# Shared feed-forward tiles inside the attention loop, and routed tiles gathered by a table of tokens

## The chip, the core and the metric

One core of a Trainium2 chip runs the whole program. The metric is device time in microseconds, the median of several executions. Of a core, these engines matter: TensorE (PE, with its weight loads PEld), VectorE (DVE), ScalarE (ACT), GpSimd (POOL) and SyncE (SP), which only issues DMAs. Each engine runs its own list of instructions strictly in order, and they meet through semaphores: an instruction that waits holds back all that stands behind it on its engine.

## What is computed

One transformer block over 2 x 2048 tokens of 256 values. `x` is normalised and modulated to `h`; sliding-window attention (16 heads of 16, each query sees the last 128 keys) is added to `x`; the new `x` is normalised and modulated again, and a feed-forward of one shared expert and one of eight routed experts (the one with the greatest logit) is added.

```python
h = _layernorm(x, axis=-1) * (1 + ca) + sa
x = x + ga * _L0_attn_ref(h, L0_attn_Wq, L0_attn_Wk, L0_attn_Wv, L0_attn_Wo)
h = _layernorm(x, axis=-1) * (1 + cb) + sb
# geglu(x, w1, w2, w3) = gelu(x @ w1) * (x @ w2) @ w3, with 256 -> 1024 -> 256
# feed-forward: geglu with the shared weights, plus geglu with those of expert argmax(h @ Wg)
x = x + gb * _L0_ffn_ref(h, ...)
```

## The kernel before

All matrix products that need it are made of three passes over operands split into a high part (fp32r) and a rest: low x high, high x low, high x high (`products`, L479). A chunk is 128 tokens, a tile 256; there are 32 chunks and 16 tiles of all tokens.

The program runs in stages. `setup` (L118) and `project` (L247) make queries, keys and values and store them in DRAM. `attend` (L507) goes over the 32 chunks, each in four steps of four heads (`QUADS`), in a software pipeline that each engine's function writes out: PE makes scores two to three steps ahead, DVE joins the two windows and takes row maxima, ACT takes the exponentials (L688), PE transposes them, ACT and DVE split them (L712, L729, L758), POOL masks the older window (L627), PE weighs the values (L915 to L920). Once per chunk come the division, the output projection, the add to `x`, the second layernorm (POOL, L637 to L662), the transposition of `h` and the logits. `h` goes to DRAM; `x` stays in SBUF (`g.x`). `chunks` (L544) runs most of the chunks in two hardware loops (`LOOPED`, L55) and writes out the others.

`route` (L1002) then finds for every token its expert (L1061 to L1068) and its place in an order sorted by expert, each expert's part rounded up to whole tiles, while the shared weights are split. `experts` (L1143) runs tiles: first the 16 shared ones, whose rows are scattered meanwhile by POOL to sorted arrays (`h_sorted`, and `x_sorted` with the shared result added, L1239), then the routed ones, expert by expert. There are 36 tiles here, 20 of them routed. A tile is, on PE, eight pieces of gate and up (12 matmuls of 256 columns each, L483 to L485), the transposition of the next tile's `h` (L1376) and eight pieces of the way down (6 matmuls each, L1404 to L1406). On ACT a piece is a Gelu (L1296) and a rounding copy `a_hi` (L1291), on DVE a product (L1326) and a rest `a_lo` (L1320). Four PSUM buffers hold gate and up. In a routed tile SP loads the sorted rows of `h` for the next tile once PE has transposed this one's (L1127), and those of `x` once POOL has scattered the last result (L1218); POOL scatters results to `out` (L1239) and, in an expert's first tile, asks for the weights of the expert after the next (L1135), which ACT (L1304) and DVE (L1333) split a piece at a time.

## Time and profile before

| | us |
|---|---|
| median of 3 runs | 1137.8 (1137.71 to 1142.28) |
| the profiled execution, its time | 1138.7 |
| its span, first to last instruction | 1136.9 |

| engine | busy us | share |
|---|---|---|
| PE | 1041.9 | 92% |
| DVE | 777.0 | 68% |
| ACT | 634.2 | 56% |
| POOL | 518.2 | 46% |

Busy time is an average over stages with different limits, so it has to be read by stage. A busy PE counts matmuls up to their modelled ends, which overlap the next ones. Idle time of an engine is put down to what ended it. In a timeline, an "x" after a line counts merged instructions, and brackets give the idle time before and its releaser. Line numbers are those of the kernel before.

### The profile page before, as it was taken

The page shows a single profiled execution, that of the slowest core. Times are in us where ns is not written, and L with a number is a line of the kernel's source. Part 1 is how long each engine was busy: PE and PEld are TensorE (multiplying, and loading weights), DVE is VectorE, ACT ScalarE, POOL GpSimd, SP SyncE. Part 2 cuts the span into 40 slices and gives each one's busy share as a digit, 9 for nine tenths or more (in the row PEclk, how much of TensorE's full clock was granted, in tenths as well). Part 3 has the DMA queues.
Part 4 walks back from the last instruction along what each step waited for, and adds up shares of the span by engine and source line. Part 5 has one row for each costly group of instructions (what it writes and reads, how often), then busy time and mean ns, then how long its engine had stood idle before and what let it go on. Part 6 is the DMA issues. An engine that isn't in the chain of part 4 may idle for free.

```text
span 1136.9 us, 32417 instructions
## 1 busy us (share of the span) xinstructions
PE 1041.9 (92%) x10824; PEld 959.3 (84%) x10825; DVE 777.0 (68%) x1833; ACT 634.2 (56%) x1638; POOL 518.2 (46%) x1186
## 2 busy tenths in 40 slices
PE   5997889999999999628999999999999999999995
PEld 5886577777777777518999999999999999999995
DVE  5995698898888898475454454446676677576653
ACT  4664678888788888425343343335354455355432
POOL 5663268788787888752332233232213223122101
PEclk9998899999999999859999999999999999999998
DMA  6998996676666767803411111111414432342110
GB/s 188 315 315 294 347 329 198 195 210 192 191 196 198 206 194 228 261 26 146 157 46 46 46 56 37 46 56 39 149 57 155 151 133 82 145 140 73 44 52 28
DMA packets 153314, 169.51 MB, mean 149 GB/s; under 512 B 9632, under 2 KB 142752, under 8 KB 153248
## 3 DMA queue, kind: packets, MB, share of 16 engines
q1 hardware_dynamic: 141728, 129.83, 37.6%
q0 software_dynamic: 11520, 38.84, 9.2%
q8 instruction: 36, 0.59, 0.2%
q14 instruction: 30, 0.25, 0.1%
HBM read 113.56 MB, written 55.08 MB: 148 GB/s over the span
## 4 chain that ended last, share of the span: by engine, by line
PE 52%; DVE 1%; DMA 1%; issue 0%; POOL 0%; ACT 0%; POOLq 0%; DVEq 0%
PE gu_ps L485 11%; PE gu_ps L483 11%; PE gu_ps L484 11%; PE y_ps L1404 6%; PE y_ps L1405 6%; PE y_ps L1406 6%; PE e_h_ps L1376 1%; DMA w_raw<-in_W 1%; DVE w_lo L1333 1%; DVE a_lo L1320 0%; POOL out_dram L1239 0%; POOL w_raw L1135 0%; DVE a L1326 0%; ACT w_hi L1304 0%; DVE gated_y L1355 0%
## 5 line engine op out<-in xcount | busy, mean ns | idle before, releaser
L483 PE MATMUL gu_ps<-e_h_hi,w_lo 128*128 128x256 f32 x1152 | 320.2, 278 | 4.9 <-DVE a L1326 3.0
L485 PE MATMUL gu_ps<-e_h_hi,w_hi 128*128 128x256 f32 x1152 | 319.4, 277 | 0.0
L484 PE MATMUL gu_ps<-e_h_lo,w_hi 128*128 128x256 f32 x1152 | 319.2, 277 | 0.0
L115 POOL TENSOR_TENSOR scrap<-scrap 128x1 f32<-128x1 f32 x339 | 71.5, 212 | 512.8 <-DVE x_rows L1362 354.2
L1296 ACT ACTIVATE gelu<-gu_ps 128x256 f32<-128x256 f32 x288 | 110.0, 382 | 323.4 <-PE gu_ps L485 323.4
L483 PEld LDWEIGHTS gu_ps<-e_h_hi,w_lo 128*128 128x128 f32 x1152 | 216.8, 188 | 6.2 <-DVE a L1326 3.2
L1326 DVE TENSOR_TENSOR a<-gelu,gu_ps 128x256 f32<-128x256 f32 x288 | 120.7, 419 | 146.2 <-ACT gelu L1296 144.8
L484 PEld LDWEIGHTS gu_ps<-e_h_lo,w_hi 128*128 128x128 f32 x1152 | 217.0, 188 | 0.0
L485 PEld LDWEIGHTS gu_ps<-e_h_hi,w_hi 128*128 128x128 f32 x1152 | 216.9, 188 | 0.0
L1404 PE MATMUL y_ps<-w_hi,a_lo 128*128 128x256 f32 x576 | 162.8, 283 | 0.5 <-DVE a_lo L1320 0.5
L1405 PE MATMUL y_ps<-w_lo,a_hi 128*128 128x256 f32 x576 | 159.4, 277 | 0.0
L1406 PE MATMUL y_ps<-w_hi,a_hi 128*128 128x256 f32 x576 | 159.3, 277 | 0.0
L688 ACT ACTIVATE probs<-s_ps,neg_max 128x128 f32<-128x128 f32 x512 | 146.7, 381 | 19.3 <-DVE neg_max L753 18.2
L627 POOL TENSOR_SCALAR_AFFINE_SELECT pt_prev<-pt 128x1024 f16<-128x1024 f16 x128 | 140.1, 1095 | 0.0
L1291 ACT ACTIVATE a_hi<-a 128x256 fp32r<-128x256 f32 x288 | 119.0, 413 | 13.5 <-DVE a L1326 10.4
L1320 DVE TENSOR_TENSOR a_lo<-a,a_hi 128x256 fp32r<-128x256 f32 x288 | 121.0, 420 | 4.2 <-ACT a_hi L1291 0.8
L1404 PEld LDWEIGHTS y_ps<-w_hi,a_lo 128*128 128x128 f32 x576 | 108.2, 188 | 0.9 <-DVE a_lo L1320 0.9
L1406 PEld LDWEIGHTS y_ps<-w_hi,a_hi 128*128 128x128 f32 x576 | 108.3, 188 | 0.0
L1405 PEld LDWEIGHTS y_ps<-w_lo,a_hi 128*128 128x128 f32 x576 | 108.3, 188 | 0.0
L915 PE MATMUL o_ps<-v_win,pt 128*128 128x49 bf16 x512 | 81.7, 184 | 22.1 <-DVE inverse_sums L767 19.3
L748 DVE COPY_PREDICATED s_ps<-pick,s_ps 128x512 f32<-128x512 uint32 x128 | 87.5, 683 | 10.7 <-PE s_ps L874 10.7
L753 DVE TENSOR_REDUCE neg_max<-s_ps 128x4 f32<-128x512 f32 x128 | 88.5, 691 | 4.4
(204 smaller groups left out, 2663.8 us busy)
## 6 DMA issues: line engine op xcount, KB each, us to landing
k_stack<-qk_scratch SPq DMA_DIRECT2D x128, 256.0 KB, 3.7
w_raw<-in_W POOLq DMA_DIRECT2D x24, 1024.0 KB, 7.4
qk_scratch<-qk_hilo SPq DMA_DIRECT2D x16, 1024.0 KB, 4.7
q_stack<-qk_scratch SPq DMA_DIRECT2D x128, 128.0 KB, 3.5
v_win<-v_scratch SPq DMA_DIRECT2D x32, 400.0 KB, 5.0
x_sorted_scratch<-zeros SPq DMA_DIRECT2D x2, 3225.0 KB, 15.8
v_scratch<-v_rows SPq DMA_DIRECT2D x16, 400.0 KB, 2.9
h_sorted_scratch<-zeros SPq DMA_DIRECT2D x2, 3200.0 KB, 13.7
```

What stands on the lines that cost most here:

```text
L483: nc.tensor.matmul(out, l_lo, r_hi, start=(i == 0), stop=False)
L484: nc.tensor.matmul(out, l_hi, r_lo, start=False, stop=False)
L485: last = nc.tensor.matmul(out, l_hi, r_hi, start=False, stop=(i == n - 1))
L627: nc.gpsimd.affine_select(out=pt_prev[:, slot].rearrange("p s h t -> p (s h) t"), in_=pt[:, slot].rearrange("p s h t -> p (s h) t"), compa ...
L688: ins = nc.scalar.activation(probs[:, slot, i], quad(p)[:, i, 1], ACT.Exp, bias=neg_max[:, slot, i:i + 1])
L1291: nc.scalar.activation(a_hi[:, j], a[:, j % 3], ACT.Copy).then_inc(s["a_hi_done"], 1)
L1296: nc.scalar.activation(gelu[:, j % 2], gu_ps[:, j % 4, 0:TILE], ACT.Gelu).then_inc(s["gelu_done"], 1)
L1320: nc.vector.tensor_tensor(a_lo[:, j], a[:, j % 3], a_hi[:, j].bitcast(F32), ALU.subtract).then_inc(s["a_ready"], 1)
L1326: nc.vector.tensor_tensor(a[:, j % 3], gelu[:, j % 2], gu_ps[:, j % 4, TILE:2 * TILE], ALU.mult).then_inc(s["mul_done"], 1)
L1404: nc.tensor.matmul(out, a_lo[:, k, cols], w_hi, start=(k == 0), stop=False)
L1405: nc.tensor.matmul(out, a_hi[:, k, cols], w_lo, start=False, stop=False)
L1406: ins = nc.tensor.matmul(out, a_hi[:, k, cols], w_hi, start=False, stop=(k == KF - 1))
```

## The change

The shared tiles leave `experts` and run inside `attend`. Its steps are numbered through (`steps`, k = 0 to 151) and all written out; the hardware loops go. Tile i's piece j runs in step 20 + 8 i + j (`tile_step`), so tile work lies in steps 20 to 147 and the scores and exponentials in steps up to 127. A step's scores are now two halves in three PSUM banks, the transposed probabilities have one bank instead of two, gate and up one instead of four. The second layernorm's `h` goes, besides to DRAM, straight from PSUM into the shared tile's operands (`s_h_hi`, `s_h_lo`). The shared weights are loaded at chunk 0 and split at steps 8 to 18 (`SPLIT_AT`), those of expert 0 at the end of attention (`SPLIT_NEXT`).

`route` goes. After chunks 7, 15, 23, 27 and 31 (`ROUTED`) DVE and PE choose the experts and count, and POOL scatters the tokens' numbers into a DRAM table with room for 4096 tokens per expert. `x` with the shared result is stored to `x_mid` in the tokens' own order. `experts` has routed tiles only: SP loads a tile's 256 numbers from the table, POOL gathers rows of `h` and `x` by them and scatters results to `out` by them. The tokens' numbers also say which batch's gate applies (`late`).

The core of the diff (scalar's, vector's, tensor's and sync's part of `attend`, then sync's and pool's part of `experts`):

```diff
-LOOPED = ((3, 15), (19, 28))
+HALVES = 2 * QUADS * CHUNKS
+FIRST_TILE = 5 * QUADS
+LAST_CHUNK = CHUNKS + 5
+ROUTED = ((0, 8), (8, 16), (16, 24), (24, 28), (28, 32))
+SPLIT_AT = tuple(2 * QUADS + n for n in (0, 1, 3, 4, 6, 7, 9, 10))
+SPLIT_NEXT = tuple(35 * QUADS + n for n in range(8))
...
+    def steps():
+
+
+        for k in range(QUADS * (LAST_CHUNK + 1)):
+            yield (k, *divmod(k, QUADS))
+
+    def tile_step(k):
+
+
+        return divmod(k - FIRST_TILE, KF) if 0 <= k - FIRST_TILE < KF * STEPS else (None, None)
...
+            if c == 0:
+                sp.wait_ge(wo_ready, 1)
+                sp.wait_ge(s["rows_done"], 4)
+                load_weights(sp, g.raw, dram["w1s"], dram["w2s"], dram["w3s"], g.shared_in)
...
+            if c == CHUNKS + 1:
+                sp.wait_ge(s["scored"], HALVES)
+                load_weights(sp, g.raw_next, *(dram[n][0] for n in ("W1", "W2", "W3")), g.next_in)
...
+            i, odd = divmod(c - 7, 2)
+            if 0 <= i < STEPS and odd == 0:
+                sp.wait_ge(s["xs_ready"], i + 1)
+                sp.dma_start(dram["x_mid"][i * TILE:(i + 1) * TILE, :].rearrange("(s p) d -> p s d", p=P),
+                             g.x[:, i * SUB:(i + 1) * SUB, :]).then_inc(s["x_mid_out"], 16)
...
+        def scatter_tokens(c):
+
+            nc.gpsimd.indirect_dma_start(
+                out=dram["table"][:, :], out_offset=bass.IndirectOffsetOnAxis(ap=g.slots[:, c:c + 1], axis=0),
+                in_=g.number[:, c:c + 1], in_offset=None).then_inc(s["scattered"], 16)
...
+        for k, c, p in steps():
+            i, j = tile_step(k)
+            f = k - FIRST_TILE
+            if live(k + 1):
+                exps(2 * k + 2)
+            if p == 0 and inside(c, 2):
+                act.wait_ge(s["att_transposed"], c - 1)
+                nc.scalar.activation(att_t[:].rearrange("p k t -> p (k t)"), rows_ps[:, 0:D],
+                                     ACT.Copy).then_inc(s["att_t_ready"], 1)
+            if p == 1 and inside(c):
+                act.wait_ge(v_in[c % RING], 16 * (c // RING + 1))
+                at_least(act, s["pv_done"], QUADS * (c - RING + 1))
+                nc.scalar.activation(v_minus[:, c % RING], v_win[:, c % RING, 1], ACT.Copy, scale=-1.0
+                                     ).then_inc(s["v_minus_ready"], 1)
+            if live(k):
+                act.wait_ge(s["p_transposed"], k + 1)
+                at_least(act, s["pv_done"], k - 2)
+                nc.scalar.activation(flat(pt[:, k % RING, 0]), pt_ps[:], ACT.Copy).then_inc(s["hi_done"], 1)
+            if live(k + 1):
+                exps(2 * k + 3)
+            if p == 0 and inside(c, 3):
+                act.wait_ge(s["rstd_ready"], c - 2)
+                at_least(act, s["h_ready"], c - 3)
+                nc.scalar.activation(xn[:], g.x[:, c - 3, :], ACT.Identity,
+                                     bias=minus_mean[:], scale=rstd[:]).then_inc(s["xn_ready"], 1)
+            if i is not None:
+                act.wait_ge(s["gu_done"], f + 1)
+                at_least(act, s["mul_done"], f - 1)
+                nc.scalar.activation(g.gelu[:, f % 2], gu_ps[:, 0:TILE], ACT.Gelu).then_inc(s["gelu_done"], 1)
+            if p == 2 and inside(c, 3):
+                tile, part = divmod(c - 3, SUB)
+                act.wait_ge(s["h_transposed"], c - 2)
+                at_least(act, s["h_parts_ready"], c - 3)
+                nc.scalar.activation(h_t[:].rearrange("p k t -> p (k t)"), rows_ps[:, 0:D], ACT.Copy)
+                at_least(act, s["gu_done"], KF * (tile - 1))
+                nc.scalar.activation(g.s_h_hi[:, tile % 2, :, part * P:(part + 1) * P],
+                                     rows_ps[:, 0:D].rearrange("p (k t) -> p k t", k=KD),
+                                     ACT.Copy).then_inc(s["h_t_ready"], 1)
+            if live(k) and k % 2:
+                act.wait_ge(s["rest_left"], k // 2 + 1)
+                nc.scalar.activation(flat(pt[:, k % RING, 1]), pt_ps[:], ACT.Copy).then_inc(s["odd_lo_done"], 1)
+            if i is not None:
+                act.wait_ge(s["mul_done"], f + 1)
+                at_least(act, s["y_step"], f - KF + 1)
+                nc.scalar.activation(g.a_hi[:, j], g.a[:, f % 3], ACT.Copy).then_inc(s["a_hi_done"], 1)
+            if k in SPLIT_AT:
+                n = SPLIT_AT.index(k)
+                if n == 0:
+                    act.wait_ge(g.shared_in, 48)
+                    act.wait_ge(s["stores_landed"], 1)
+                nc.scalar.activation(g.w_hi[0][:, pieces(n)], g.raw[:, pieces(n)], ACT.Copy
+                                     ).then_inc(s["hi_split"], 1)
...
+        def product(f):
+            dve.wait_ge(s["gelu_done"], f + 1)
+            at_least(dve, s["a_ready"], f - 2)
+            nc.vector.tensor_tensor(g.a[:, f % 3], g.gelu[:, f % 2], gu_ps[:, TILE:2 * TILE],
+                                    ALU.mult).then_inc(s["mul_done"], 1)
+
+        def add_shared(i):
+            dve.wait_ge(s["y_step"], KF * (i + 1))
+            at_least(dve, s["xs_ready"], i)
+            at = i // (STEPS // B)
+            nc.vector.tensor_tensor(g.gated[:], y_ps[:].rearrange("p (s d) -> p s d", s=SUB),
+                                    g.gate_b[:, at:at + 1, :].broadcast_to([P, SUB, D]), ALU.mult
+                                    ).then_inc(s["y_used"], 1)
+            dve.wait_ge(s["y_used"], i + 1)
+            x = g.x[:, i * SUB:(i + 1) * SUB, :]
+            nc.vector.tensor_tensor(x, x, g.gated[:], ALU.add).then_inc(s["xs_ready"], 1)
...
+        def gate_and_up(i, j):
+
+            if j == 0:
+                pe.wait_ge(s["h_parts_ready"], SUB * (i + 1))
+                if i == 0:
+                    pe.wait_ge(s["lo_split"], PIECES)
+                    pe.wait_ge(p_sems["qk_split"], STEPS + 2)
+            at_least(pe, s["mul_done"], KF * i + j)
+            cols = slice(j * P, (j + 1) * P)
+            for which in range(2):
+                products(nc, gu_ps[:, which * TILE:(which + 1) * TILE],
+                         [(*weights(g, 0, which, kd, cols, F), g.s_h_hi[:, i % 2, kd], g.s_h_lo[:, i % 2, kd])
+                          for kd in range(KD)], s["gu_done"] if which else None)
...
+        for k, c, p in steps():
+            i, j = tile_step(k)
+            f = k - FIRST_TILE
+            if live(k):
+                transpose_probs(k)
+            if 2 * k + 4 < HALVES:
+                scores(2 * k + 4)
...
+            if i is not None:
+                gate_and_up(i, j)
...
+            if live(k) and k % 2:
+                leave_rest(k)
+            if live(k - 2):
+                weigh(k - 2)
+            if 2 * k + 5 < HALVES:
+                scores(2 * k + 5)
+            for kk in range(KF):
+                if kk < KF - 2 and tile_step(k - 2) == (i, kk) and i is not None:
+                    down(i, kk)
+                if kk >= KF - 2 and f >= KF and f % KF == 0 and f // KF <= STEPS:
+                    down(f // KF - 1, kk)
...
+        def load_index(sp, at):
+            sp.dma_start(index[:], dram["table"][ds(at, TILE), :].rearrange("(p s) o -> p (s o)", p=P)
+                         ).then_inc(s["index_in"], 16)
...
+                def body(i, slot, nxt, e, first):
+                    at = sp.snap(sp.to_reg(e * T + (i - first) * TILE))
+                    sp.wait_ge(s["index_free"], i)
+                    sp.sem_inc(s["index_asked"], 1)
+                    load_index(sp, at)
...
+                def gather(name, which, out, done):
                     for c in range(SUB):
                         nc.gpsimd.indirect_dma_start(
...
+                            out=out[:, c, :], out_offset=None, in_=dram[name][:, :],
+                            in_offset=bass.IndirectOffsetOnAxis(ap=which[:, c:c + 1].bitcast(U32), axis=0)
+                        ).then_inc(s[done], 16)
+
+                pool.wait_ge(s["index_in"], 16)
+                gather("h_rows", index, rows, "rows_in")
+                nc.gpsimd.tensor_copy(index_x[:], index[:]).then_inc(s["index_x_ready"], 1)
+                pool.wait_ge(s["index_x_ready"], 1)
+                gather("x_mid", index_x, x_rows, "x_in")
+                pool.wait_ge(s["rows_in"], SUB * 16)
+                apart_on_pool(nc, g, 8).then_inc(s["index_free"], 1)
+                load_next_weights(pool, 1)
+
+                def body(i, slot, nxt, e, first):
+                    pool.wait_ge(s["index_in"], 16 * (i + 1))
+                    pool.wait_ge(s["h_transposed"], i)
+                    apart_on_pool(nc, g, 9)
+                    gather("h_rows", index, rows, "rows_in")
+                    pool.wait_ge(s["x_ready"], i)
+                    apart_on_pool(nc, g, 10)
+                    for c in range(SUB):
+                        nc.gpsimd.indirect_dma_start(
+                            out=dram["out"][:, :],
+                            out_offset=bass.IndirectOffsetOnAxis(ap=index_x[:, c:c + 1].bitcast(U32), axis=0),
+                            in_=x_rows[:, c, :], in_offset=None).then_inc(s["x_rows_out"], 16)
+                    pool.wait_ge(s["x_rows_out"], SUB * 16 * i)
+                    apart_on_pool(nc, g, 11)
+                    nc.gpsimd.tensor_copy(index_x[:], index[:]).then_inc(s["index_x_ready"], 1)
                     pool.wait_ge(s["index_x_ready"], i + 1)
+                    apart_on_pool(nc, g, 12)
+                    gather("x_mid", index_x, x_rows, "x_in")
+                    pool.wait_ge(s["rows_in"], SUB * 16 * (i + 1))
+                    apart_on_pool(nc, g, 13).then_inc(s["index_free"], 1)
                     if nxt is not None and (not isinstance(nxt, int) or nxt + 1 < E):
                         pool.wait_ge(s["lo_split"], nxt + 1)
-                        apart_on_pool(nc, g, 4)
+                        apart_on_pool(nc, g, 14)
                         load_next_weights(pool, nxt + 1)
```

## Rows read from the trace of the kernel before

**Rows 1.** The page's first part: busy time, share of the span, instructions.
```profile
PE 1041.9 (92%) x10824; PEld 959.3 (84%) x10825; DVE 777.0 (68%) x1833; ACT 634.2 (56%) x1638; POOL 518.2 (46%) x1186
```

**Rows 2.** Windows by stage: length, each engine's busy time, PE's clock, DMA share, GB/s.
```profile
186.00:470.00 284.00, 268.36 (x3997) 213.71 (x3997) 245.59 (x617) 242.60 (x683) 229.61 (x562) 1.00 0.71 206
486.00:510.00 24.00, 3.18 (x9) 1.89 (x8) 20.83 (x36) 6.84 (x5) 12.53 (x17) 0.50 0.03 11
510.00:535.00 25.00, 21.42 (x163) 20.63 (x164) 14.55 (x29) 12.44 (x27) 7.01 (x12) 0.94 0.48 169
535.00:786.00 251.00, 250.96 (x2213) 250.77 (x2212) 123.59 (x300) 91.91 (x255) 78.06 (x164) 1.00 0.18 59
786.00:1128.00 342.00, 338.81 (x2956) 338.23 (x2954) 225.75 (x497) 163.24 (x396) 77.50 (x148) 1.00 0.29 101
```

**Rows 3.** Timeline of ACT, once per chunk: start, length; chunks looped, then written out.
```profile
242.98 0.38 ACT L737 ACTIVATE att_t<-rows_ps 128x256 f32<-128x256 f32 x1 [0.89 <-PE rows_ps L925]
253.59 0.38 ACT L737 ACTIVATE att_t<-rows_ps 128x256 f32<-128x256 f32 x1 [0.89 <-PE rows_ps L925]
...
436.72 0.38 ACT L737 ACTIVATE att_t<-rows_ps 128x256 f32<-128x256 f32 x1 [0.88 <-PE rows_ps L925]
447.24 0.38 ACT L737 ACTIVATE att_t<-rows_ps 128x256 f32<-128x256 f32 x1 [0.88 <-PE rows_ps L925]
```

**Rows 4.** Timeline of ACT around its two table loads: start, length, what, idle before.
```profile
0.95 1.28 ACT L196 ACT_TABLE_LOAD   x1 [0.81 <-PEq L1545]
2.83 0.20 ACT L196 ACTIVATE cond_e<-cond 128x4 f32<-128x4 f32 x1 [0.60 <-DMA cond<-in_c]
...
508.65 0.60 ACT L1286 ACTIVATE e_h_hi<-e_h_ps 128x512 fp32r<-128x512 f32 x1 [16.62 <-PE e_h_ps L1376]
509.27 1.28 ACT L1296 ACT_TABLE_LOAD   x1
513.07 0.38 ACT L1296 ACTIVATE gelu<-gu_ps 128x256 f32<-128x256 f32 x1 [2.52 <-PE gu_ps L485]
```

**Rows 5.** Lines of ACT and DVE by form: count, busy, mean, idle before.
```profile
L1291 ACT ACTIVATE a_hi<-a 128x256 fp32r<-128x256 f32 x288 | 119.0, 413 | 13.5 <-DVE a L1326 10.4
L1296 ACT ACTIVATE gelu<-gu_ps 128x256 f32<-128x256 f32 x288 | 110.0, 382 | 323.4 <-PE gu_ps L485 323.4
L1304 ACT ACTIVATE w_hi<-w_raw 128x768 fp32r<-128x768 f32 x64 | 53.4, 834 | 6.7 <-DMA w_raw<-in_W 6.7
L1326 DVE TENSOR_TENSOR a<-gelu,gu_ps 128x256 f32<-128x256 f32 x288 | 120.7, 419 | 146.2 <-ACT gelu L1296 144.8 <-issue 1.4
```

**Rows 6.** Timeline of one routed tile's end: PE's next tile, then POOL's scatter.
```profile
889.18 0.28 PE L483 MATMUL gu_ps<-e_h_hi,w_lo 128*128 128x256 f32 x1
891.01 0.19 POOL L115 TENSOR_TENSOR scrap<-scrap 128x1 f32<-128x1 f32 x1 [11.78 <-DVE x_rows L1362]
891.75 0.99 POOL L1239 DMA_INDIRECT out_dram<-x_rows,index_x  x1
893.04 0.97 POOL L1239 DMA_INDIRECT out_dram<-x_rows,index_x  x1 [0.30 <-issue]
895.55 0.58 POOL L115 TENSOR_TENSOR scrap<-scrap 128x1 f32<-128x1 f32 x2 [1.53 <-DMA out_dram<-x_rows,index_x]
```

**Rows 7.** Timeline of POOL, ACT and SyncE: a scatter issued behind 3 MB.
```profile
508.45 2.63 POOL L1135 DMA_DIRECT2D w_raw<-in_W  x3 [8.34 <-issue]
513.27 0.99 POOL L1239 DMA_INDIRECT h_sorted_scratch<-rows,index_h  x1 [0.30 <-issue]
519.57 0.84 ACT L1304 ACTIVATE w_hi<-w_raw 128x768 fp32r<-128x768 f32 x1 [6.11 <-DMA w_raw<-in_W]
520.31 8.67 SPq L1127 DMA_DIRECT2D rows<-h_rows_scratch  x2
```

**Rows 8.** Timeline of PE: attention's first score.
```profile
110.49 0.59 PE L871 MATMUL s_ps<-mask,identb 128*128 128x512 bf16 x1 [6.87 <-issue]
```

**Rows 9.** DMA issues: count, size, median us to landing.
```profile
cond<-in_c SPq DMA_DIRECT2D x1, 2.0 KB, 1.9
```

More of the change, by code:

```diff
@@ L1378, in transpose_h, with body @@
                     ins.then_inc(s["h_transposed"], 1)
[L1380 to L1386 removed]
+                def body(i, slot, nxt, e, first):
                     for j in range(KF):
                         if j == 0:
[L1389 removed]
+                            pe.wait_ge(s["h_ready"], i)
                         pe.wait_ge(s["mul_done"], KF * i + j + 1)
```

1163 lines of the change are left out of this document (568 added, 595 removed).

## The prediction

> **What bounds the kernel now.** I read the busy totals first, then the busy time by stage, then the lines inside each stage. Over the span of 1136.9 us TensorE (PE) is busy for 92% [rows 1]. By stage this splits [rows 2]. In the two stages of tiles, 535 to 1128 us, PE is busy without a gap worth naming and ACT for under half: these stages go at PE's pace. In attention (186 to 470) PE shows 94%, but ACT is busy 242.6 of 284 us (85%) and DVE 86%: three engines are nearly full there, and PE's figure contains the modelled ends of many short matmuls. Between them, 486 to 510, the routing leaves PE with 3.2 us of work in 24.
>
> The pace of attention is read from one instruction that comes once per chunk: 10.61 us apart inside a hardware loop and 10.52 where the chunks are written out [rows 3]. So a step (a quarter of a chunk, four heads) takes 2.65 us, and writing all chunks out, as the change does, should cost nothing by itself. ACT's share of a step is 0.85 x 2.65 = 2.27 us.
>
> **The change, part by part.** The working goes against the profiled execution: span 1136.9 us, its time 1138.7, 0.1% above the median of 1137.8. All sizes below are differences to that span.
>
> *Taken out.* The shared tiles leave their own stage: 510 to 786 us, -276 [rows 2]. The routing stage 486 to 510 goes too: -24.
>
> *Put into attention: 107 steps.* Tile work runs in steps 20 to 147, attention's scores and exponentials in steps up to 127. The exponentials for the next step are issued in steps 0 to 126, so in steps 20 to 126, 107 of them, ACT alternates within each step: two pairs of Exp, a Gelu, then Exp again. The trace has an ACT_TABLE_LOAD of 1.283 us before its first Exp and another before its first Gelu [rows 4]; in all of attention, where only Exp and copies run, there is none. So I expect two loads in every such step, 213 in all. They sit in ACT's own instruction stream, which is nearly full already. A step on ACT: 2.27 (as before) + Gelu 0.38 + a_hi 0.41 [rows 5] + 0.10 for a quarter of one more 256-wide copy, s_h_hi, priced like the Gelu + 2 x 1.283 = 5.73 us. Neighbouring ACT instructions overlap by about 0.1 (three such places less, 5.5 as the lower end). The wait of a_hi for DVE's product, which takes 0.42 [rows 5], is filled by other copies in three steps of four; with a late exponential now and then I take 6.0, and 6.6 as the upper end. The loads need no data: the second one starts 0.02 us after the copy ahead of it and is over before PE's result comes [rows 4]. That hides them from PE's latency, but not from ACT's sum. The other engines fit under 6.0: PE needs at most its old 2.65 plus an eighth of a tile, 18 matmuls at 251/2213 = 0.113 [rows 2] = 2.04, so 4.7 at most; DVE 2.29 plus two 0.42 passes and some 0.6 for halved row maxima and shared adds, 3.7; POOL was at 81% of 2.65. So 107 x (6.0 - 2.65) = **+358** (ends +305 and +423).
>
> *The first 20 steps* gain eight pieces of weight split on ACT at 0.83 [rows 5], +7, where ACT has 0.38 us free per step: +4 to +7. The shared weights are asked for only after the gates are made (about step 4) and are needed in step 8; 3 MB took 11.1 us to land (508.45 to 519.57, [rows 7]), about as long as those four steps, so a wait of 0 to 8. I take +9 together. At the start, chunk 0's queries are asked for one projection step sooner; PE idles 6.9 us there before its first score [rows 8], so 0 to -7: I take -2.
>
> *The drain.* Steps 127 to 147 hold tile work alone, with one gate/up buffer where the tiles before had four. Chain of a step: 12 matmuls x 0.113 + 0.16 until the last one's end, Gelu 0.38, product 0.42, three hand-overs of about 0.08: 2.6 us, 21 times 55 us. The split of expert 0's weights (+5) and the last routing on DVE, some 30 small operations (+6), lie in the same steps: 66. Before, one step and the 16 us between two of the stages, 470 to 486, stand there [rows 2]: **+47** (ends +35, +65).
>
> *Entry to the routed tiles.* Last add, store of x, then in the new block a load of the table, two gathers, transpose and split before PE can begin: 2.3 for the table, 2.3 + 1.5 for the gather (below), about 2 for transpose and split, some 5 for the last tile's add and store and the rest for registers and the change of block, in which the old kernel left PE 3.2 us of work in 24 [rows 2]. **+20** (ends +12, +28).
>
> *Routed tiles.* Before, SyncE loaded sorted rows a tile ahead (342/20 = 17.1 us per tile, [rows 2]). Now POOL does it by index, in one order: gather h for tile i+1, wait for x of tile i, scatter it, gather x for i+1, release the index buffer, so that SyncE may load the index of i+2; only then the gather of h for i+2. What is queued behind the wait for x is therefore the h of the tile after next, and PE waits for that after the gate/up half of tile i+1. From the start of that tile on PE (889.18) x is finished at +1.83 (891.01), and scattered and landed at 895.55, another 4.54 [rows 6]. Then: copy hand-over 0.35, gather x as long as the scatter pair, 2.26 (891.75 to 894.01), release 0.2, index load 2.3 (0.4 issue and 1.9, the landing of the smallest load, [rows 9]), hand-over 0.35, gather h 2.26 plus 1.54 until landed: h is there at 15.6. PE wants it after 96 x 0.113 = 10.9. Stall 4.7, period 17.1 + 4.7 = 21.8; 13 tiles.
> In six tiles POOL also issues an expert's weights ahead of that gather, on the same queue. What that does is seen at 513.27: a scatter issued behind 3 MB (done issuing at 514.26) let SyncE go on only at 520.31, just after the weights had landed (519.57, where ACT's wait ends) [rows 7], while the scatter at 893.04 needed 1.5 us after its issue [rows 6]. The weights begin at about 9.4 here, land 11.1 later, h at about 21.2: stall 10.3, and after long idling the granted clock is low (0.50, the 1.2 GHz level, in 486 to 510, where PE had little to do [rows 2]), say 1.5 more: 29 us. The sum: 17 + 13 x 21.8 + 6 x 29 = 474 against 342: **+132** (no trace shows a gather; 0 if the chain fits under 10.9, +220 if each of its links is a third longer).
>
> **Sum.** -276 - 24 + 358 + 9 - 2 + 47 + 20 + 132 = +264: span 1401, time 1403 us, 23% above the median.
>
> *A page against a row.* Around the two loads no standstill is seen: cond_e starts 0.60 us after the first load ended, and that idle time was ended by a DMA [rows 4]. The Trainium skill (ScalarE: Activation LUTs, What ACT_TABLE_LOAD costs) gives each switch a drain of about 1380 ns beside the load's 1283. By that page 213 switches would cost 294 us more and the sum would be 1697; the 0.60 speaks against it, but no run here has yet shown a load between two full activations.
>
> **The rivals.**
> (a) *TensorE stays the bound everywhere* (the other side). Then 107 steps cost 4.3 (between 3.7 and 4.7), and routed tiles stay at 17.1: 1403 - 107 x 1.7 - 132 = 1089, faster by 4%. It decides where ACT's additions fall under about 2 us per step, that is with fewer than one load per step, and h arrives within 10.9 us. For it: the loads show only that Exp's set lacks Gelu [rows 4]; if Gelu's set held Exp, one load would do. Against it: the index chain would stall PE all the same [rows 6]. Chance 0.05.
> (b) *One load only, but the gather chain holds*: 1403 - 182 = 1221. Chance 0.07.
> (c) *The gather chain hides*, loads as forecast: 1403 - 132 = 1271. For it: landings may overlap more than I let them. Chance 0.10.
> (d) *Attention and tiles do not overlap* (the change doesn't do what it says): each engine's order makes a step as long as both chains, 2.65 + 2.6 + 2.57 = 7.8: 1403 + 107 x 1.8 = 1596. Against: no instruction of the one chain needs the other's result in the same step. Chance 0.05.
> (e) *ACT stands still around each load*, for as long as the load itself takes: 213 x 1.283 = 273 more, 1676. For it: no row shows a load between two activations that follow at once. Against it: the 0.60 us [rows 4]. Chance 0.03. It is the page's drain, above, priced by the row.
> (f) *PE's clock falls in the gaps of a step* (PE busy some 4.2 of 6.0): at 0.50 PE would need 8.4: 1403 + 257 = 1660. Against it: attention with its gaps was granted 1.00, the 2.4 GHz level, from 186 to 470 [rows 2]. Chance 0.03.
>
> **How the numbers follow.** Forecast 1403, chance 0.65; its own bounds, the ends above not all at once, are 1330 to 1500. To leave out no more than 2 in 10 the range takes in (c) and (b) and stops short of (d) to (f) and (a): 1205 to 1530, which holds nearly all of the forecast, (b) and (c), 0.8. What measurement can tell from no change is about 0.5%. Faster: (a), 0.05. Slower: the forecast and (b) to (f), 0.93. Within 0.5%: 0.02, for (b) and (c) each come true in part.
>
> **What would show each step.** In the profile after: some 213 ACT_TABLE_LOADs of 1.28, ACT the busiest engine in the overlapped stretch at over 90% and PE at about 70% there; a chunk each 24 us (10.6 if I am wrong on all of it, 17 if PE bounds it). In the routed stage PE idle before the transposes of the rows for 4 to 5 us per tile, 10 after weight loads, ended by the gather. The prediction is wrong if the loads number a handful, or if PE runs through the routed tiles at 17.1.

## The result, and the profile after

| | before | after |
|---|---|---|
| median | 1139.9 (1137.7 to 1142.3) | 1518.2 (1514.4 to 1525.0) |
| ratio | | 1.3325, 95% interval 1.3264 to 1.3386 |
| profiled execution, its span | 1138.7, 1136.9 | 1514.4, 1512.8 |

The change made the kernel a third slower. The forecast of 1403 had the sign right, and what sets the pace of the overlapped steps, and was 115 us too low. The range, up to 1530, holds the time; the forecast's own bounds, 1330 to 1500, do not.

The page's busy totals after, to be read against [rows 1]:

```profile
PE 1211.0 (80%) x10794; PEld 1092.8 (72%) x10795; DVE 842.2 (56%) x2133; ACT 926.4 (61%) x1871; POOL 567.7 (38%) x1165
...
L777 ACT ACT_TABLE_LOAD x107 | 137.3, 1283 | 1.9
L725 ACT ACT_TABLE_LOAD x106 | 136.0, 1283 | 1.9
L1457 PE MATMUL e_h_ps<-ident,rows 128*128 128x128 f32 x84 | 21.5, 405 | 139.7 <-DMA rows<-h_rows_scratch,index 139.7
```

ACT's busy time grew by 292 us, and 273.3 of it are the 213 table loads that were forecast. PE is busy 169 us longer with about as many matmuls (10794, 10824 before). It also waits 139.7 us for the rows that POOL gathers. The windows by stage, to be read against [rows 2] (length; busy PE, PEld, DVE, ACT, POOL; PE's clock; DMA share; GB/s):

```profile
117.00:202.00 85.00, 75.49 (x694) 55.52 (x693) 66.57 (x157) 55.97 (x145) 37.27 (x75) 0.78 0.64 201
202.00:879.00 677.00, 581.43 (x5907) 501.50 (x5906) 415.84 (x1104) 611.93 (x1141) 260.81 (x578) 0.95 0.32 83
879.00:960.00 81.00, 66.35 (x555) 61.77 (x555) 40.88 (x114) 29.41 (x68) 23.05 (x51) 0.94 0.15 51
960.00:973.00 13.00, 1.12 (x4) 0.72 (x4) 0.45 (x2) 0.60 (x1) 5.29 (x8) 0.52 0.20 60
973.00:1508.00 535.00, 392.55 (x2960) 387.39 (x2960) 230.17 (x537) 165.71 (x396) 175.93 (x266) 0.86 0.20 71
```

They are the first 20 steps, the overlapped steps, the drain, the entry, and the routed tiles. Where the time stands against the forecast is read from one instruction that ACT runs once per chunk (the copy `v_minus`, in the second step of each chunk) and from the first split of gathered rows (972.56):

| stretch | before | forecast | after | after less forecast |
|---|---|---|---|---|
| start to chunk 0 | 125.8 | 123.8 | 123.1 | -1 |
| chunk 0 to 5 (19 plain steps, one overlapped) | 57.2 | 69.6 | 84.5 | +15 |
| chunk 5 to 31 (104 overlapped steps) | 278.4 | 626.8 | 663.1 | +36 |
| chunk 31 to the first routed tile | | 98.2 | 101.8 | +4 |
| routed tiles | 342 | 474 | 535.4 | +61 |
| end | 8.9 | 8.9 | 4.8 | -4 |

An overlapped chunk is as forecast (24.0), three in a row on ACT:

```profile
488.19 0.87 ACT L761 ACTIVATE v_minus<-v_win 128x800 bf16<-128x800 bf16 x1
511.89 0.87 ACT L761 ACTIVATE v_minus<-v_win 128x800 bf16<-128x800 bf16 x1
535.83 0.87 ACT L761 ACTIVATE v_minus<-v_win 128x800 bf16<-128x800 bf16 x1
```

That is 23.70 and 23.94, or 5.95 per step. Inside a step ACT works without a gap (timeline, start and length):

```profile
500.51 0.64 ACT L725 ACTIVATE probs<-bank,neg_max 128x128 f32<-128x128 f32 x2
501.17 1.28 ACT L777 ACT_TABLE_LOAD   x1
502.46 0.39 ACT L777 ACTIVATE gelu<-bank 128x256 f32<-128x256 f32 x1
502.74 0.59 ACT L789 ACTIVATE pt<-bank 128x512 f16<-128x512 f32 x1
503.33 0.42 ACT L793 ACTIVATE a_hi<-a 128x256 fp32r<-128x256 f32 x1
503.77 1.28 ACT L725 ACT_TABLE_LOAD   x1
505.06 0.63 ACT L725 ACTIVATE probs<-bank,neg_max 128x128 f32<-128x128 f32 x2
```

The load starts 0.02 us after the exponentials end, and Gelu 0.01 us after the load. This is what [rows 4] could not show: between two activations no standstill is added. What goes besides the load's 1.28 us is the overlap of neighbours: the Gelu's 502.46 + 0.39 runs 0.11 past the start of the copy behind it, and nothing runs beside a load. Three things were not in the forecast, or not at their size.

**Chunks behind a routing batch.** Of the 26 overlapped chunks 20 last 23.8; the other six, from the one in which a batch is ranked, last 28.6 and 37.6, 29.2 and 29.5, 29.2 and 32.8: 44 us too much in all. ACT's copies around the first of them:

```profile
350.32 0.87 ACT L761 ACTIVATE v_minus<-v_win 128x800 bf16<-128x800 bf16 x1
378.96 0.87 ACT L761 ACTIVATE v_minus<-v_win 128x800 bf16<-128x800 bf16 x1
416.60 0.87 ACT L761 ACTIVATE v_minus<-v_win 128x800 bf16<-128x800 bf16 x1
```

In the 37.6 us chunk there is a stretch in which hardly anybody works (window 386 to 395, then the first instructions behind it on PE and ACT):

```profile
386.00:395.00 9.00, 0.54 (x21) 0.45 (x19) 1.54 (x4) 1.66 (x3) 0.00 (x0) 0.75 0.69 52
...
395.03 0.20 PE L1094 MATMUL bank<-v_win,pt_prev 128*128 128x48 bf16 x1 [8.49 <-issue]
...
395.25 0.39 ACT L777 ACTIVATE gelu<-bank 128x256 f32<-128x256 f32 x1 [7.57 <-remote]
```

PE stops amid a row of matmuls and waits for nothing that the profile shows. The DMA engines are busy (0.69) and move 52 GB/s.

**Idling and the clock in routed tiles.** PE's waits there:

```profile
PE e_h_ps L1457 <- DMA rows<-h_rows_scratch,index: 127.5, 19, 10.3
```

That is close to the forecast's 123 (13 x 4.7 + 6 x 10.3). But after each wait PE is slow. The transposes after one, and two windows of 4 us from there on:

```profile
1440.77 1.11 PE L1457 MATMUL e_h_ps<-ident,rows 128*128 128x128 f32 x4 [4.54 <-DMA rows<-h_rows_scratch,index]
...
1441.00:1445.00 4.00, 4.00 (x20) 4.00 (x20) 1.77 (x6) 0.60 (x1) 0.00 (x0) 0.50 0.00 0
1445.00:1449.00 4.00, 4.00 (x35) 4.00 (x35) 0.00 (x0) 0.00 (x0) 0.00 (x0) 0.97 0.00 0
```

20 matmuls at the 1.2 GHz level and 35 at almost all 2.4 GHz: some 2 us lost. In the first 1.9 us after each of the 19 waits the granted clock was 0.50 to 0.68. In the whole stage PE is busy 392.6 us, where [rows 2] has 338.8.

**The first 20 steps** take 4.2 us each. PE's clock there was 0.78 (the window from 117 above); before, in the like place, it was 1.00:

```profile
121.00:186.00 65.00, 57.06 (x768) 42.82 (x767) 53.94 (x120) 50.98 (x145) 37.08 (x81) 1.00 0.95 303
```

### The profile page after: what moved, and what is told of

It is laid out like the page before. It is cut to its first block and busy times, and to the rows that moved or that the text cites. A ratio compares the mean times of both kernels' runs of the same rounds, so it can differ in the third digit from the quotient of the medians.

```text
span 1512.8 us, 30977 instructions
## 1 busy us (share of the span) xinstructions
PE 1211.0 (80%) x10794; PEld 1092.8 (72%) x10795; DVE 842.2 (56%) x2133; ACT 926.4 (61%) x1871; POOL 567.7 (38%) x1165
## 5 line engine op out<-in xcount | busy, mean ns | idle before, releaser
L495 PE MATMUL gu_ps<-e_h_hi,w_lo 128*128 128x256 f32 x640 | 181.6, 284 | 4.8 <-DVE a L1416 3.1
L496 PE MATMUL gu_ps<-e_h_lo,w_hi 128*128 128x256 f32 x640 | 180.9, 283 | 0.0
L497 PE MATMUL gu_ps<-e_h_hi,w_hi 128*128 128x256 f32 x640 | 180.8, 283 | 0.0
L725 ACT ACTIVATE probs<-bank,neg_max 128x128 f32<-128x128 f32 x512 | 161.6, 372 | 18.5 <-DVE neg_max L820 15.5
L495 PE MATMUL bank<-s_h_hi,w_lo 128*128 128x256 f32 x512 | 160.1, 313 | 5.9 <-DVE a L881 5.8
L496 PE MATMUL bank<-s_h_lo,w_hi 128*128 128x256 f32 x512 | 148.2, 290 | 0.0
L497 PE MATMUL bank<-s_h_hi,w_hi 128*128 128x256 f32 x512 | 147.5, 288 | 0.0
L1046 PE MATMUL bank<-k_stack,q_stack 64*128 64x256 f32 x512 | 134.3, 344 | 0.0
L1457 PE MATMUL e_h_ps<-ident,rows 128*128 128x128 f32 x84 | 21.5, 405 | 139.7 <-DMA rows<-h_rows_scratch,index 139.7
L817 DVE COPY_PREDICATED bank<-pick,bank 128x256 f32<-128x256 uint32 x256 | 107.9, 421 | 31.7 <-PE bank L1046 22.3
L820 DVE TENSOR_REDUCE neg_max<-bank 128x2 f32<-128x256 f32 x256 | 108.7, 425 | 8.8
```

What stands on the lines that cost most here:

```text
L495: nc.tensor.matmul(out, l_lo, r_hi, start=(i == 0), stop=False)
L496: nc.tensor.matmul(out, l_hi, r_lo, start=False, stop=False)
L497: last = nc.tensor.matmul(out, l_hi, r_hi, start=False, stop=(i == n - 1))
L725: ins = nc.scalar.activation(probs[:, slot, head], half_scores(hq)[:, i, 1], ACT.Exp, bias=neg_max[:, slot, head:head + 1])
L817: nc.vector.copy_predicated(windows[:, :, 1], pick, windows[:, :, 0]).then_inc(s["joined_ready"], 1)
L820: nc.vector.tensor_reduce(neg_max[:, n % RING, 2 * a:2 * a + 2], windows[:, :, 1], AX.X, ALU.max, negate=True).then_inc(s["max_ready"], 1)
```

## The experiments

Differences are between medians, against 1518.2. The expectations were written against the profiled 1514.

**What a table load costs.** One more Gelu between the two pairs of exponentials of each overlapped step:

```diff
+            if live(k + 1) and i is not None:
+                nc.scalar.activation(g.scrap[:, 15:16], g.eps[:, 0:1], ACT.Gelu)
```

> The change's kernel with one Gelu of a single column added between the two pairs of exponentials of each overlapped step, which forces two more table loads per step and changes nothing that is computed. My theory (a load costs its own 1.283 us of ACT's time and no more, and ACT sets the step): 107 x (2 x 1.283 + 0.2 for the added instruction) = +296, about 1810. Rival 1, a standstill of some 1.3 us around each load as well: +570, about 2085. Rival 2, ACT has room and the loads are hidden in part: under +150, below 1665.

Measured: 1793.0, ratio to before 1.5714 (1.5664 to 1.5764), +275. The copies of chunks 6 to 8:

```profile
253.82 0.85 ACT L763 ACTIVATE v_minus<-v_win 128x800 bf16<-128x800 bf16 x1
289.26 0.85 ACT L763 ACTIVATE v_minus<-v_win 128x800 bf16<-128x800 bf16 x1
324.70 0.85 ACT L763 ACTIVATE v_minus<-v_win 128x800 bf16<-128x800 bf16 x1
```

A step goes from 5.95 to 8.86: 2.91, the two loads of 1.283 and 0.34 for the rest: the added instruction is 0.20 long, and the loads part neighbours that overlapped. So ACT sets the step, and a load costs its own length and little more. The batches cost less here (8 us in all), which is why the total is below the forecast. The Trainium skill (ScalarE: Activation LUTs, What ACT_TABLE_LOAD costs) adds a drain of about 1380 ns to each switch, 2.66 us in all. By that page two switches would be 5.3 us, an estimate; this trace disagrees, with 2.91 per step.

**What is left without them.**

```diff
-nc.scalar.activation(g.gelu[:, f % 2], gu_ps[:, 0:TILE], ACT.Gelu)
+nc.scalar.activation(g.gelu[:, f % 2], gu_ps[:, 0:TILE], ACT.Copy)
```

> The change's kernel with one function replaced: the shared tiles copy the gate half where they took Gelu, so the shared expert's result is another one and ACT needs no table switch in the overlapped steps; every other instruction is the same. My theory: the 213 loads lie on ACT's path, which sets the step of 5.95 us; without them ACT needs 5.95 - 2 x 1.283 = 3.4 per step and TensorE takes over. From before I put TensorE at 4.7 per step: 107 x (5.95 - 4.7) = -134, about 1380. Rival 1, TensorE is already close behind (its busy time in the overlapped stretch after the change is 581.4 us, 5.4 per step): -60, about 1455. Rival 2, nothing but ACT holds the step, -273, about 1240. Rival 3, the loads are hidden and something else holds the step: no change, 1514.

Measured: 1455.6, ratio 1.2775 (1.2740 to 1.2809), -63: rival 1. Four chunks of it as one window:

```profile
222.88:306.95 84.07, 83.04 (x889) 73.17 (x890) 59.24 (x161) 51.18 (x141) 35.58 (x85) 1.00 0.37 109
```

PE is busy 99% of 84.07 us, 5.25 per step, at full clock. My 4.7 for PE was too low, and this is the floor that stands 0.7 below ACT's 5.95. Even with no loads the kernel is 28% slower than before.

**Attention alone in its new form.** The tile steps begin when attention is over:

```diff
-FIRST_TILE = 5 * QUADS
-LAST_CHUNK = CHUNKS + 5
+FIRST_TILE = (CHUNKS + 4) * QUADS
+LAST_CHUNK = CHUNKS + 4 + 2 * STEPS
...
-            i, odd = divmod(c - 7, 2)
+            i, odd = divmod(c - 2 - FIRST_TILE // QUADS, 2)
...
-                at_least(act, s["gu_done"], KF * (tile - 1))
...
-                pe.wait_ge(s["h_parts_ready"], SUB * (i + 1))
+                pe.wait_ge(s["h_parts_ready"], SUB * STEPS)
```

> The change's kernel with the shared tiles' first step put from 20 to 144, so that all attention runs first in its new form (written out, half scores in three banks, one bank of transposed probabilities) and the 128 tile steps follow in the form of the drain; the tiles then read the parts of h that the last two tiles left, since there is room for two, so the shared result is another one, with the same instructions. Two table loads instead of 213. My theory, by the prediction: attention costs 2.65 per step as before, the tile steps 2.6 to 2.9: start to first exponential 117 + 128 x 2.65 + 16 + 128 x 2.75 + entry 20 + routed stage 535 = 1379, about -135. Rival, the new form of attention is itself slower, as the first 20 steps of the change show (85 us, 4.25 per step): 117 + 544 + 16 + 352 + 20 + 535 = 1584, about +70.

Measured: 1560.8, ratio 1.3684 (1.3647 to 1.3722), +43: nearer to the rival. The copies of chunks 9 to 11, and the window of four chunks:

```profile
262.75 0.87 ACT L761 ACTIVATE v_minus<-v_win 128x800 bf16<-128x800 bf16 x1
275.69 0.87 ACT L761 ACTIVATE v_minus<-v_win 128x800 bf16<-128x800 bf16 x1
288.64 0.87 ACT L761 ACTIVATE v_minus<-v_win 128x800 bf16<-128x800 bf16 x1
...
236.86:288.64 51.78, 48.41 (x602) 37.89 (x601) 44.40 (x125) 40.19 (x110) 34.82 (x85) 1.00 0.56 159
```

12.94 per chunk where [rows 3] has 10.6: the new form costs 0.59 per step by itself, without tiles and with two table loads instead of 213. Chunks behind a batch again stand out (20.7 and 30.8, 20.4 and 26.6, 20.7 and 26.6). And since 1560.8 is more than 1518.2, overlap as such does save 43 us against the same parts one after the other, though it pays the loads; without them (1455.6) it saves 105.

**Why: scores in halves.** Before, four score matmuls follow each other, two on each half of PE's rows; after, each half comes by itself. PE's rows for one step of before, and for one half of the kernel `sequential`:

```profile
271.95 0.51 PE L874 MATMUL s_ps<-k_stack,q_stack 64*128 64x256 f32 x4
...
252.62 0.50 PE L1045 MATMUL bank<-k_stack,q_stack 64*128 64x256 f32 x2
```

Two alone last as long as four. In the kernel before I parted the four by a matmul over all rows:

```diff
+                if a and not no_prev:
+                    nc.tensor.matmul(s_ps[:, p % 2, 1, 0:8], g.identb[:], g.mask[:, 0:8], start=True, stop=True)
```

> The kernel before with one thing added: in each step of attention TensorE's four score matmuls (two on each half of its rows) are parted in the middle by a matmul of 8 columns over all rows, whose result the next one overwrites. My theory: the two halves of the rows work side by side when their matmuls follow each other (in the trace of before the four together take 0.51 us, in the change's trace two of one half alone take 0.50); parted they do not, and a step costs TensorE 0.3 to 0.55 more. Attention is nearly full there (2.65 per step, TensorE busy 94%): 120 steps (the 8 with a mask stay as they are) x 0.3 to 0.5 = +36 to +60, about 1185. Rival 1, the merged rows mislead and the halves never overlapped: only the filler, 120 x 0.05 = +6, 1145. Rival 2, they do, but TensorE has that much room: +6 or less, though its busy time in attention rises.

Measured: 1192.2, ratio 1.0460 (1.0435 to 1.0486), +53. PE's rows of one step:

```profile
271.71 0.50 PE L876 MATMUL s_ps<-k_stack,q_stack 64*128 64x256 f32 x2
272.14 0.18 PE L873 MATMUL s_ps<-mask,identb 128*128 128x8 bf16 x1
272.25 0.49 PE L876 MATMUL s_ps<-k_stack,q_stack 64*128 64x256 f32 x2
```

ACT's copies, once per chunk as in [rows 3]:

```profile
212.14 0.38 ACT L737 ACTIVATE att_t<-rows_ps 128x256 f32<-128x256 f32 x1 [1.70 <-PE rows_ps L927]
224.35 0.38 ACT L737 ACTIVATE att_t<-rows_ps 128x256 f32<-128x256 f32 x1 [1.70 <-PE rows_ps L927]
```

A chunk of attention takes 12.2 instead of 10.6: 0.40 per step, of which the filler's own time on PE is 0.11 (272.14 to 272.25). So the halves did work side by side, and parting them explains 0.3 to 0.4 of the 0.59; the rest was not taken apart. The Trainium skill (TensorE: Matmul & The Clock Gate, Part 3: Packing small matmuls) says that matmuls placed on different parts of the array run at the same time; the trace agrees, four in 0.51.

Put together again, in the kernel without switches, at the end of the step (with the ranks taken early as below):

```diff
             if live(k):
                 transpose_probs(k)
-            if 2 * k + 4 < HALVES:
-                scores(2 * k + 4)
...
+            if 2 * k + 4 < HALVES:
+                scores(2 * k + 4)
             if 2 * k + 5 < HALVES:
                 scores(2 * k + 5)
```

> The kernel without table switches (copy in place of Gelu in the overlapped steps, 1455.6) with both halves of a step's scores issued together at the end of the step instead of one at its start and one at its end; for that the ranks are taken earlier on DVE, as in the run slots_early. My theory: TensorE is the bound there (busy 83.0 of 84.1 us over four chunks, 5.2 per step) and parting the halves costs it 0.44 per step: 107 x 0.44 = -47, and -4 for the ranks: about 1405. Rival, the first half's scores now come later than DVE and ACT want them and the chain over maxima, exponentials and transposes holds the step instead: no gain or a loss, 1455 to 1520.

Measured: 1491.0, ratio 1.3108 (1.3048 to 1.3168), 35 more than without switches: the rival. One row of PE and the window of four chunks:

```profile
301.81 0.51 PE L1054 MATMUL bank<-k_stack,q_stack 64*128 64x256 f32 x4
...
271.95:357.00 85.05, 75.95 (x890) 68.43 (x890) 55.62 (x162) 49.00 (x141) 35.08 (x84) 1.00 0.37 107
...
DVE bank L817 <- PE bank L1054: 27.9, 16, 3.1
```

PE got its half microsecond back: 75.95 us of work for four chunks, 83.04 before, or 4.75 per step, the prediction's 4.7. But a chunk lasts 21.3, as without the edit (21.0), now with PE idle: DVE waits for the scores in every step (the last line, 27.9 us in these four chunks), so the chain that starts with them holds the step. Most of the 35 is lost ahead of the tiles: chunk 0 to 5 takes 106.8 us where the kernel without switches takes 80.5, with PE's clock at 0.63 where that has 0.83; what the chain and the clock each cost there is not shown. This placement does not give both; whether another would was not tried.

**The standstills.** First the scatters were held back until attention is over:

```diff
-                waiting = list(range(*ROUTED[ROUTE_AT[c]]))
+                waiting += list(range(*ROUTED[ROUTE_AT[c]]))
...
-                if waiting:
+                if waiting and k >= QUADS * (CHUNKS + 1):
```

> The change's kernel with the token numbers' scatters into the table held back: those of the first four batches are issued with the last one's in the drain, after attention. My theory: the standstills in the chunk behind each batch (in the change's trace the chunks at 379, 589 and 790 us last 37.6, 29.5 and 32.8 us and not 23.8, together 28 us) come from those scatters; they leave those places, -25 to -30 there, and either vanish (time about 1488) or come up again in the drain (time about 1510, with standstills seen there). Rival, they come from the routing's own work on DVE and PE: the chunks stay as long and the time is 1514.

Measured: 1518.7, ratio 1.3333 (1.3299 to 1.3366), no change. The three chunks behind the batches last 23.70 each, and in the drain, where the scatters now are, Gelus that otherwise follow at 2.7 to 5.4 us stand 14.4 and 23.0 us apart. The standstill goes where the scatters go. Then each entry of the table got 64 bytes (`PITCH = 16`; the table's first fill and the load of a tile's numbers follow it):

```diff
-                               ("h_rows", [T + P, D], F32), ("x_mid", [T + P, D], F32), ("table", [E * T, 1], I32)):
+                               ("h_rows", [T + P, D], F32), ("x_mid", [T + P, D], F32), ("table", [E * T * PITCH, 1], I32)):
...
-route_order.step(nc.vector.tensor_tensor(held[:, 0:n], held[:, 0:n], chosen_f[:, 0:n], ALU.mult))
+route_order.step(nc.vector.scalar_tensor_tensor(held[:, 0:n], held[:, 0:n], float(PITCH), chosen_f[:, 0:n],
+                                                ALU.mult, ALU.mult))
```

> The change's kernel with 64 bytes between two entries of the table instead of 4, so that each scattered number has a piece of DRAM of its own; the same scatters at the same places, one multiplication of the slots by 16, and an index load of 256 single numbers. My theory: during the standstills the DMA engines are busy (share 1.0) and move only 9 GB/s, with instruction fetches and loads among them, because many 4-byte writes next to each other have to wait for one another; apart they do not, and the chunks behind the batches fall by 25 to 30 us together: about 1487, less 0 to 20 us lost again to slower index loads in the routed stage. Rival 1, any 4-byte write costs this: no change in those chunks. Rival 2, it is the number of descriptors that POOL issues: no change either; the scatters held back then tell whether they are the cause at all.

Measured: 1494.5, ratio 1.3133 (1.3094 to 1.3173), -24. ACT's copies of the chunk behind the first batch:

```profile
375.78 0.87 ACT L763 ACTIVATE v_minus<-v_win 128x800 bf16<-128x800 bf16 x1
399.45 0.87 ACT L763 ACTIVATE v_minus<-v_win 128x800 bf16<-128x800 bf16 x1
```

23.67 instead of 37.6, and 23.67 and 23.68 behind the others. The same scatters, spread over more memory, no longer stop anybody: both rivals fall. What the loads do meanwhile (DMA view, packets and the queue of loads with its share of 16 engines), first 14 us of a standstill in `sequential`, with what the engines did in them, then 16 us at the like place of `wide_pitch`:

```profile
DMA packets 354, 0.25 MB, mean 18 GB/s; under 512 B 17, under 2 KB 354, under 8 KB 354
q1 hardware_dynamic: 354, 0.25, 97.4%
...
318.00:332.00 14.00, 0.00 (x0) 0.00 (x0) 0.00 (x0) 0.00 (x0) 3.62 (x10) 0.58 0.97 18
...
DMA packets 2658, 2.14 MB, mean 134 GB/s; under 512 B 224, under 2 KB 2656, under 8 KB 2656
q1 hardware_dynamic: 2592, 2.11, 44.3%
```

A packet of a load occupies its engine 14 x 16 x 0.974 / 354 = 0.62 us in the one and 0.044 us in the other. So the numbers written close together hold up the loads. Why engines with operands at hand stand still as well is not shown. Late instructions would fit, and the expectation above names their fetches among the traffic, but the DMA view of the change's trace has no packet of the instruction queues from 380 to 402, and PE and ACT go on at 395 without one; the cause stays open. Of the gain, 11 us were lost again in the routed stage (546 us in place of 535), where the index load now fetches single numbers.

The chunk in which a batch is ranked has its own 5 us: DVE frees PE late. That operation moved ahead (`take_ranks`, the first half of `find_slots`):

```diff
+            if p == 2 and c in ROUTE_AT and c < CHUNKS + 3:
+                take_ranks(ROUTE_AT[c])
             if 2 * k + 4 < HALVES:
                 join_and_max(2 * k + 4)
...
```

> The change's kernel with the one DVE operation that frees TensorE after the ranking moved ahead of a join, a maximum and a division in DVE's order; everything else is the same. My theory: in four chunks TensorE stands 4 us at the ranking because DVE comes to that operation late (chunks of 28.6, 29.2, 29.2 us against 23.8), and ACT's Gelu waits behind it; 4 x 3 to 4 us go, about 1500. Rival, ACT has the time to make it up later in the chunk or another wait takes its place: under -4, 1512.

Measured: 1511.3, ratio 1.3251 (1.3214 to 1.3287), which overlaps the change's own interval. These chunks fell from 28.6, 29.2 and 29.2 to 27.7, 27.6 and 28.2. The rival holds: most of the 5 us stays, behind what wait is not shown.

**The gather.** One more small buffer for a tile's numbers, and h gathered a tile earlier:

```diff
-                    pool.wait_ge(s["index_in"], 16 * (i + 1))
-                    pool.wait_ge(s["h_transposed"], i)
+                    pool.wait_ge(s["index_in"], 16 * (i + 2))
+                    pool.wait_ge(s["h_transposed"], i + 1)
                     gather("h_rows", index, rows, "rows_in")
...
-                    nc.gpsimd.tensor_copy(index_x[:], index[:]).then_inc(s["index_x_ready"], 1)
+                    nc.gpsimd.tensor_copy(index_x[:], middle[:]).then_inc(s["index_x_ready"], 1)
...
+                    nc.gpsimd.tensor_copy(middle[:], index[:]).then_inc(s["middle_ready"], 1)
```

> The change's kernel with the routed tiles' rows of h gathered one tile earlier: the numbers of a tile are kept in one more small buffer, so that POOL gathers h of tile i+2 before it waits for x of tile i. My theory: TensorE's waits for the gather in the routed stage (127.5 us in 19) and its low clock after each of them (busy 392.6 against 338.8 before, 54 us) both go: the stage falls from 535 to about 350, the time to about 1333. Rival 1, the gather still stands behind an expert's weights on POOL's queue: six or seven tiles keep a wait of 5 us or more, -140, about 1375. Rival 2, the waits go but the clock stays at 0.86 for another reason: -127, about 1387. Rival 3, the delay moves to the gather of x and DVE holds the tile instead: under -50, over 1465.

Measured: 1353.1, ratio 1.1874 (1.1809 to 1.1938), -165. The routed stage as a window:

```profile
975.00:1347.00 372.00, 356.89 (x2960) 355.75 (x2960) 230.22 (x537) 163.47 (x397) 185.25 (x291) 0.98 0.29 103
```

No wait for gathered rows is left in it, not even behind weights, and PE is busy 356.9 us, 36 less, at a clock of 0.98 instead of 0.86. All three rivals fall. To part idling from clock, PE was given work in its wait and the gather left alone:

```diff
+                    for _ in range(36):
+                        nc.tensor.matmul(warm[:, 0:TILE], g.w_hi[slot][:, 0:P], h_hi[:, 0], start=True, stop=True)
                     transpose_h(i + 1)
```

> The change's kernel with 36 extra matmuls per routed tile on TensorE, between its gate/up half and its wait for the next gathered rows, written to a PSUM bank that nobody reads; nothing else is touched, and the gather comes no sooner. My theory: TensorE's idling before the gather lowers the granted clock (0.50 from the transposes on, for some 4 us of the down half), and of the 54 us by which TensorE is busier in the routed stage than before most is that; with about 4.2 us of filler in the plain tiles' 4 us of idling the clock stays up there: some 2 us less in each of 13 tiles and 1 in the others, -25 to -40, about 1480. Rival 1, the clock does not depend on that idling: no gain, and the filler comes out even, 1515. Rival 2, the filler itself delays tiles whose rows are there already: +10 to +30.

Measured: 1496.1, ratio 1.3156 (1.3103 to 1.3209), -22, a little under my -25 to -40. A plain tile without and with the filler:

```profile
1442.55:1466.40 23.85, 19.19 (x150) 18.98 (x150) 9.31 (x25) 6.24 (x17) 7.32 (x12) 0.93 0.11 34
...
1427.30:1449.44 22.14, 21.90 (x187) 21.69 (x186) 9.29 (x25) 6.25 (x17) 7.32 (x12) 1.00 0.11 37
```

36 more matmuls make the tile 1.7 us shorter: the clock stays at 1.00 where the wait is filled. In tiles with longer waits it still falls; 46.2 us of waits are left.

**The sum, and the floor.** All three mends that keep the result, then the same with the copy in place of Gelu:

> The change's kernel with the three edits that kept its result: rows of h gathered a tile earlier, 64 bytes between the table's entries, ranks taken earlier. If the terms are separate they add: 1514 - 162 (gather) - 33 (the standstills behind the batches; the slower index loads are hidden once the gather runs ahead) - 4 = about 1315. Rival, the slower index loads still hold tiles: about 1335.

Measured: 1315.9, ratio 1.1552 (1.1523 to 1.1581), -202 where the three alone sum to -196. The terms add.

> The three edits of the run all_three together with the copy in place of Gelu in the overlapped steps (so the shared result is another one): all that the runs found against the overlap taken away at once, as a floor for it. My theory: 1316 - 59 (the loads, as measured without them) and another -10 because the batches cost more where no load leaves slack: about 1250, still 10% above the kernel before, since TensorE needs 5.2 us for an overlapped step where attention and an eighth of a tile apart took 2.65 + 2.0. Rival: with the standstills gone, TensorE fits into less than 5 per step and the time comes under 1200.

Measured: 1247.4, ratio 1.0944 (1.0905 to 1.0983). No run of this form came below the kernel before.

## Why the prediction was right, and where its sizes failed

- **The range.** 1518 lies above the 1500 that the forecast gave itself as its upper bound. No term and no rival of the prediction came out between 1500 and 1530, so that the range still holds the time is luck.
- **The loads (+358).** Right in number (213), length (1.283) and effect: 5.95 per step against 6.0, ACT busy without gaps. The row with the 0.60 us [rows 4] pointed the right way; rival (e) and the drain fall with `two_more`.
- **"PE needs at most 4.7".** Wrong: 5.25 (`no_switch`). The step that failed is "writing all chunks out should cost nothing by itself": I compared the loop with straight code [rows 3], but not the halving of the scores, which takes away what ran side by side. It did not move the forecast, as ACT's 5.95 lay above it, but it made the price of the loads wrong: without either of them the kernel gains 63, where rival (b) had 182 for one load fewer. That 182 was 107 x 1.7, taken from (a)'s 4.3 per step; one load is 107 x 1.283 = 137. Of the +358 some 75 (107 x 0.7) thus hang on the loads, and the rest would have come from PE. PE's share in the overlapped stretch, forecast at 70%, is 581.4 of 677 us (86%).
- **The first 20 steps (+9; measured +24).** The new form's 2.4 per chunk is 12 of it. The other 12, with the splits of weights and the first chunks' waits in them, I did not take apart; `sequential`, without tiles, has them too (85.7 us for the same five chunks). PE's clock from chunk 0 to 5 was 0.76 here and 0.71 there, a term that the prediction did not have in this place; what it costs was not measured.
- **The batches: not in the sum at all.** I costed the last batch in the drain and the first four at nothing, without naming the work that hides them. They cost 44: about 28 of standstills from the scatters, the rest from the ranks.
- **Drain and entry (+47 and +20).** Together right: 101.8 from chunk 31 to the first routed tile against 98.2.
- **Routed tiles (+132; measured +193).** The chain over POOL, the queueing behind weights and the waits were right in sum (127.5 against 123). Their spread was not: seven waits are of 4.0 to 4.7 us, six of 6.0 to 7.4, where ACT and DVE split weights in that tile, and six of 8.7 to 10.3, with a weight load ahead of the gather. The term that failed is the clock: I gave 1.5 us to six tiles, 9 in all, on the ground that idling is long there. Here the clock was low after every wait, those of 4.0 us too; PE was busier by 54, of which 36 went with the waits in `gather_ahead`; the other 18 stayed and were not taken apart. Rival (f) had the mechanism, in the wrong stage: in the overlapped steps the clock stayed at 1.00 from 231 to 327 us.
- **The other rivals.** (a) would have needed PE at 4.3 per step; it needs 5.25. (c) came true only when POOL's order was changed. (d) falls with the 5.95 per step, where it had 7.8; `sequential` (1560.8) has no overlap either, but no loads in its steps, and is not that rival.

The +111 of the span over the forecast is thus +61 in the routed stage (the 36 of the clock behind waits, less the 9 that were priced, are 27 of it), +36 in the overlapped chunks (batches), +15 in the first ones, and -1 elsewhere.

## What to carry to other kernels

Before work is moved beside other work, add up what the fullest engine pays for the mixture, table loads included, and then ask the same of the next engine: here mending the first bound uncovered a second one 12% below it. When a move needs its operands cut differently (scores in halves for want of banks), price the cut itself, on the kernel before, by one small edit. A wait of PE, where PE sets the pace, cost more than its length here, since the clock was low after it; take such waits out by gathering a step earlier, and fill them if that can't be.

## What the runs showed of the hardware

- A table load between two activations costs 1.283 us, with no standstill around it (0.02 and 0.01 us); only the overlap of the two, 0.11 us elsewhere in the step, goes. With four loads in a step a pair and one small Gelu cost 2.91.
- Four score matmuls, two on each half of PE's rows, take 0.51 us; two on one half take 0.50.
- After a wait of 4.5 us PE was granted 0.50 for about 4 us more of full work.
- With 4-byte numbers scattered to neighbouring places a packet of a load took 0.62 us, and PE, ACT and DVE stood for up to 16 us (`sequential`); with 64 bytes from one to the next it took 0.044 us and nothing stood (`wide_pitch`).
